# One multiplication per head on VectorE in the 4-head pass of a four-layer graph network

**Profile.** The page is one execution under the profiler, slowest core; times in us unless marked ns, Lnnn a source line. Parts: engine busy times, 40 slices in busy tenths (PEclk is TensorE's granted clock), DMA queues, the critical chain, the costliest instruction groups (busy, mean ns, idle before and its releaser), DMA issues.

```text
span 8109.8 us, 103311 instructions
## 1 busy us (share of the span) xinstructions
PE 4522.5 (56%) x20642; PEld 3176.4 (39%) x20643; DVE 4372.0 (54%) x11395; ACT 2513.9 (31%) x7600; POOL 4656.1 (57%) x5272
## 2 busy tenths in 40 slices
PE   2445445967777787754555556344444463444445
PEld 1333333545555555543333334233333342333333
DVE  4444444667777677745555557344444462444446
ACT  0000000357777677634444445311111130000003
POOL 5666664445455445466666665555555536666661
PEclk6777777989898889977777778676777786767776
DMA  2333334366666566543333333333333343333334
GB/s 78 91 91 92 91 91 82 134 194 197 189 197 186 176 185 196 138 147 109 109 110 108 107 107 66 116 100 102 98 101 102 103 119 92 91 90 92 91 91 87
DMA packets 499185, 962.08 MB, mean 119 GB/s; under 512 B 105402, under 2 KB 296605, under 8 KB 491711
## 3 DMA queue, kind: packets, MB, share of 16 engines
q0 software_dynamic: 240064, 696.46, 31.4%
q1 hardware_dynamic: 258845, 263.03, 10.0%
HBM read 895.84 MB, written 64.63 MB: 118 GB/s over the span
## 4 chain that ended last, share of the span: by engine, by line
PE 37%; another core or an unknown queue 23%; DVE 21%; issue 12%; DVEq 5%; ACT 1%; DMA 1%; SPq 0%; POOL 0%; ACTq 0%; POOLq 0%
PE bank L1027 21%; DVE acc L1543 7%; PE bank L1053 4%; DVE acc L1525 3%; DVE ohc L1532 2%; PE bank L1315 2%; DVE ohc L1535 2%; DVE ring L1745 1%; PE bank L1104 1%; DVEq L1514 1%; PE bank L1106 1%; PE bank L1105 1%; DVEq L1510 1%; DVE acc L1522 1%
## 5 line engine op out<-in xcount | busy, mean ns | idle before, releaser
L1027 PE MATMUL bank<-ring,ohc 128*128 128x256 f32 (+3 forms) x8800 | 2957.7, 479 | 2261.5 <-DVE acc L1543 1235.6
L1027 PEld LDWEIGHTS bank<-ring,ohc 128*128 128x128 f32 x8800 | 1935.2, 238 | 2874.5 <-DVE acc L1543 1350.0
L712 POOL DMA_INDIRECT ring<-g_t,stage x1760 | 1735.0, 986 | 1104.9 <-issue 465.6
L712 POOL DMA_INDIRECT ring<-kv_t,stage x880 | 865.8, 984 | 867.8 <-PE bank L1027 593.6
L1525 DVE TENSOR_TENSOR acc<-acc,bank 128x261 f32 (+1 forms) x1760 | 747.1, 424 | 1117.1 <-remote 617.1
L712 POOL DMA_INDIRECT ring<-in_x,stage x880 | 837.8, 952 | 429.0 <-issue 235.2
L712 POOL DMA_INDIRECT ring<-xs_t,stage x880 | 835.6, 950 | 418.1 <-issue 234.3
L1543 DVE TENSOR_TENSOR acc<-acc,bank 128x256 f32 x1760 | 736.9, 419 | 205.4 <-DVE acc L1543 116.1
L827 ACT ACTIVATE ring<-ring 128x32 f32<-128x32 f32 x3520 | 751.2, 306 | 0.6 <-issue 0.6
L796 ACT ACTIVATE ohc<-iota,rel_c 128x128 f32<-128x128 f32 x1760 | 559.8, 389 | 356.2 <-remote 176.9
L850 ACT ACTIVATE cl<-cl 128x1 f32<-128x1 f32 (+3 forms) x111 | 22.5, 203 | 1897.6 <-DVE mx L1738 837.2
(11 more groups left out here) (312 smaller groups left out, 5933.3 us busy)
## 6 DMA issues: line engine op xcount, KB each, us to landing
aux<-relb_t SPq DMA_DIRECT2D x56, 1024.0 KB
aux<-q_t SPq DMA_DIRECT2D x880, 64.0 KB
relx<-relb_t SPq DMA_DIRECT2D x55, 512.0 KB
ring<-g_t,stage POOLq DMA_INDIRECT x1760
x<-ring SPq DMA_DIRECT2D x21, 896.0 KB, 4.2
ring<-x SPq DMA_DIRECT2D x21, 896.0 KB, 9.3
mk<-mk SPq DMA_DIRECT2D x445, 32.1 KB
ring<-in_x,stage POOLq DMA_INDIRECT x880
```

The lines of the kernel that those rows point to most:

```text
L712: g_.indirect_dma_start(out=rings[L][:, slot, 0:W], out_offset=None, in_=table[L][:, :], in_offset=bass.IndirectOffsetOnAxis(ap=stage[:, s ...
L1027: return mm(banks[k % AB][:, 0:width], ohc[:, hot, :], rg[:, slot, vo:vo + width], start=True, stop=True)
```

**Old kernel.**

| quantity | value |
|---|---|
| time, median of 3 runs | 8116.46 us (8070.78 to 8138.63) |
| the profiled execution's own time | 8111.64 us |
| its span in the profile | 8109.8 us |
| GpSimd busy | 4656.1 us (57%) |
| TensorE matmul busy | 4522.5 us (56%) |
| VectorE busy | 4372.0 us (54%) |
| ScalarE busy | 2513.9 us (31%) |

**Computes.**

```python
h = (x @ W).reshape(n, heads, ch)
es = (h * a_src).sum(-1)
ed = (h * a_dst).sum(-1)
e = jax.nn.leaky_relu(es[src] + ed[dst], SLOPE)
m = jax.ops.segment_max(e, dst, num_segments=n)
w = jnp.exp(e - m[dst])
den = jax.ops.segment_sum(w, dst, num_segments=n)
alpha = w / den[dst]
msg = h[src] * alpha[:, :, None]
out = jax.ops.segment_sum(msg, dst, num_segments=n)
...
h = _gat(x, src, dst, W1, a1_src, a1_dst, b1, HEADS, HID, True)
h = jax.nn.relu(_layernorm(h, ln_g, ln_b))
out = _gat(h, src, dst, W2, a2_src, a2_dst, b2, 1, D_OUT, False)
```

**Change tried.** In pass 2 `weigh` no longer makes one multiplication of two tensors over 2 or 4 tiles, with the weights broadcast over 64 columns. It loops over tiles and heads and makes one `tensor_scalar` of 128x64 for each, in place, with the weight as a number per partition: 4 instructions per tile, 3520 in the pass in place of 330. The callers, the semaphores and the order are as before.

```diff
                     def weigh(c, rset, k, n):
 
+                        if L == 2:
+                            for t in range(rset * G + k, rset * G + k + n):
+                                for h in range(H):
+                                    part = rg[:, t, 64 * h:64 * h + 64]
+                                    ins = v.tensor_scalar(part, part, rg[:, t, po_ + h:po_ + h + 1], None, ALU.mult)
+                            return ins
                         four = rg[:, rset * G + k:rset * G + k + n, :]
                         vv = four[:, :, po_ - 256:po_].rearrange("p s (h d) -> p s h d", h=H)
                         wv = four[:, :, po_:po_ + H].unsqueeze(3).to_broadcast([128, n, H, 256 // H])
```

**Outcome.** The kernel after the change takes 8163.85 us (median of 13 runs, 8131.35 to 8199.41), the kernel before 8096.93 us (13 runs, 8070.78 to 8138.63).

What follows compares the result with a forecast made beforehand. Pass 2 was taken as a loop between GpSimd, TensorE and VectorE, none with slack throughout. VectorE's 12 to 15 us more a batch, less 4 absorbed, left 220 to 300 us; 8116 + 245 gave 8360 us, range 8230 to 8500.

Steps and rivals of the forecast that it cites:

- 245: Whole kernel: the forecast rise in us, added to 8116 to give 8360 us.
- The direction, slower: Whole kernel: chances of 0.90 for slower by over 1%, 0.07 for within 1%, 0.03 for faster by over 1%.
- The length of the small multiplications: VectorE in pass 2: 128x64 multiplications 0.165 to 0.19 us apart, sixteen for four tiles taking 2.7 to 3.1 us.
- the share that was taken as absorbed: Pass 2: 4 us a batch absorbed, as VectorE's short waits for TensorE, 6 us a batch, shrink when VectorE is late.
- 8 to 11 us a batch on the path: Pass 2: VectorE's added time left after absorption, 220 to 300 us over 27.5 batches.
- The way to the other side: GpSimd in pass 2: gathers fall from 1027 to about 950 ns, saving 68 us, time 8050 us; faster by over 1%: 0.03.

**Why the time rose by 67 us and not by 245.**

The main cause: in this pass VectorE stood idle for 20.9 us of every 52.1 us batch ahead of its additions, because TensorE's sums came late while GpSimd issued gather instructions beside them, and the small multiplications moved into that idle time. Over the first 24 batches VectorE's busy time rose from 28.0 to 39.5 us a batch, its waits there fell to 8.3 us, and the batch grew by 0.5 us. Another 21 us came in the last three batches, where the gathers run out. With three of four gather instructions left out, which leaves 5.6 us of such waits a batch, the same change cost 278 us (7601.32 to 7879.67 us).

**The direction, slower, was right.** The measured ratio is 1.0074 (1.0055 to 1.0093), which lies within 1% of no change, a case that had been given a chance of 0.07, against 0.90 for slower by over 1%.

**The length of the small multiplications was right.** They were put 0.165 to 0.19 us apart, 2.7 to 3.1 us for the sixteen of four tiles. The trace after shows them 0.163 us apart, 2.73 us for sixteen, and VectorE was busy for 11.5 us more a batch. The Trainium skill, "VectorE: DVE Perf Modes", section on the TRN2 errata, says that instructions reading SBUF pay a fixed extra latency each. The trace agrees in kind: a multiplication of 128x64 took 249 ns (median), and one of 128x256 in the same form, tried by itself, 348 ns, so four times the columns took 1.4 times as long.

**The step that failed is the share that was taken as absorbed.** The prediction let 4 us a batch be absorbed, out of 6 us of short waits that the profile puts down to TensorE. It left out what stood in the same row beside them: 260.8 us of waits whose releaser the profile could not name, 10 us a batch. They were waits for TensorE's sums all the same: in the program an addition waits for TensorE's counter of finished sums, and in the batch shown in the timeline the counter rose 8.8 us after the matrix product's own record. These waits were the larger part, and in the first 24 batches of the two profiled executions 11.0 of the 11.5 us were absorbed in place of 4 (the 67 us, spread over all 27.5 batches, are 2.4 us a batch). The prediction's 8 to 11 us a batch on the path is what the pass shows where no gathers run: the last batch went from 33.8 to 43.7 us, and with a quarter of the gather instructions a batch went from 36.3 to 46.2 us.

**How full the idle time now is** shows in a second dose: with another small operation ahead of each multiplication VectorE was busy for 18.7 us more a batch, and the kernel took 422 us more (8585.83 us). The batch grew by 15.3 us, so only some 3 us were still absorbed: the change had taken most of the room, and the cost of VectorE's work in this pass is not a straight line.

**The way to the other side was real but small.** The prediction had said that the two-tensor form slows the gathers, worth 68 us. Gathers did go from 1027 to 954 ns. With that alone, VectorE's length kept nearly the same by multiplying a whole tile by one number, the kernel took 8101.34 us in place of 8126.35 us, a gain of 25 us with an interval from 0 to 41. So it paid back a part at most and did not turn the sign.

**What makes the sums late was narrowed, not found.** Leaving out the large loads of the pass changed nothing (8114.92 us, ratio 0.9997), and fetching 16 rows in place of 128 in each gather did not shorten the waits (22.2 us a batch). Leaving out three of four gather instructions took the waits down to 5.6 us a batch. But the number of gather instructions is not enough either: with the second dose on VectorE all of them were there, the waits were 4.9 us a batch, and none ahead of an addition was without a named releaser. So the lateness comes with gathers and also hangs on how the engines' work falls together in time; by which part of the chip TensorE, or the counter that tells of its sum, is held back stays open. Whether the small multiplications only fill the waits or also make the sums less late was not parted: the largest such wait fell from 9.5 to 4.8 us. Leaving out gathers also relieves GpSimd, whose gathers alone take 40 us of a batch, so that pair shows that the idle time hid the cost, and not how much of it the late sums made and how much GpSimd's pace.

**What to carry to other kernels.**

A wait that the profile puts down to no engine is still a wait: count it as possible room for longer work on the engine that waits, and ask what ends it from the program's own semaphores. The length of an operation tells what it adds to a queue, not to the time. A stretch of the same loop in which a suspected partner is absent, such as the last batch here, shows the cost without hiding (9.9 us a batch against 0.5), and a second dose shows how much room is left.

**What the runs showed of the hardware.**

- The form of a VectorE operation changed GpSimd's pace. Gathers that overlapped a wide multiplication of two SBUF tensors took 1.147 us against 0.953 us for the others, with narrow two-tensor multiplications 1.14 against 0.945 us, and with one number per partition 0.956 against 0.95 us. The Trainium skill, "SBUF — State Buffer", section "Who interferes with whom", says that a VectorE instruction with two SBUF inputs contends with a GpSimd instruction that reads SBUF. The trace agrees, taking it that a gather reads its indices there.
- The same section of the Trainium skill's page "SBUF — State Buffer" says that `tensor_scalar` can, in its 2-port modes, also hold the pair of ports that VectorE shares with GpSimd. By the runs here that was little: beside multiplications of 128x256 by one number a gather took 0.967 us, elsewhere 0.948 us.
- A gather instruction of 16 rows took nearly the time of one of 128: 937 ns against 1027 ns with the wide multiplications, 855 against 954 ns with the small ones.
- Between TensorE's record of a matrix product and the step of its counter lay 8.8 us in a batch with gathers issued one after the other, and 0.01 us in the last batch, without them. With the second dose on VectorE, and gathers in full number, the `remote` waits ahead of additions were gone too (none of 622 additions, against 83 such waits before).
